# Attention of layer 0 reordered: maxima over 1024 scores, one PSUM ring of three slots

**Trace summary.** How to read it: one execution, slowest core, us unless ns; L and a number is a source line. 1 busy time by engine, 2 the same in 40 slices (tenths; PEclk the granted TensorE clock), 3 DMA queues, 4 the chain that set the end, 5 groups by cost and what they waited for, 6 DMA issues and landing times. The chain is left out here.

```text
span 3815.5 us, 72850 instructions
## 1 busy us (share of the span) xinstructions
PE 3389.0 (89%) x29386; PEld 2046.4 (54%) x29584; DVE 2083.9 (55%) x2904; ACT 1601.7 (42%) x1585; POOL 1308.6 (34%) x1061
## 2 busy tenths in 40 slices
PE   6999967788877888889879999999999999979995
PEld 3444423444444444445457766776677667754442
DVE  5666657787877888788213544264326432551123
ACT  4232316766766767667222333233323332321113
POOL 4010117888877888889200011001100110010001
PEclk9999988999999999999989999999999999989997
DMA  5333231112123121221577677767766776636697
GB/s 201 130 149 121 100 141 48 57 46 106 53 89 112 46 96 62 90 90 38 203 245 288 250 231 246 270 263 233 262 237 259 247 258 243 228 111 215 218 325 256
DMA packets 233707, 654.63 MB, mean 172 GB/s; under 512 B 23156, under 2 KB 111860, under 8 KB 205736
## 3 DMA queue, kind: packets, MB, share of 16 engines
q1 hardware_dynamic: 203440, 537.44, 40.8%
q0 software_dynamic: 29584, 112.21, 7.7%
q10 hardware_dynamic: 360, 0.37, 0.0%
HBM read 479.69 MB, written 169.86 MB: 170 GB/s over the span
## 5 line engine op out<-in xcount | busy, mean ns | idle before, releaser
L590 POOL TENSOR_TENSOR exp_lo<-exp 128x1024 bf16<-128x1024 f32 x512 | 1014.9, 2009 | 214.6 <-ACT exp L849 213.8
L904 DVE TENSOR_REDUCE max_parts<-ps_s 128x1 f32<-128x512 f32 x1024 | 655.5, 683 | 202.5 <-PE ps_s L684 179.9
L849 ACT ACTIVATE exp<-ps_x,score_scale 128x1024 f32<-128x1024 f32 x512 | 559.2, 1109 | 131.1 <-PE ps_x L706 122.8
L1271 PE MATMUL ps_x<-x_pair,w_qkv_high 128*128 128x512 f16 x1536 | 461.5, 382 | 33.6 <-ACT k_relu_t L1402 17.6
L1302 PE MATMUL ps_x<-rows_of_x,tap_band 64*64 64x256 f32 x7680 | 425.0, 378 | 0.9 <-issue 0.9
L684 PE MATMUL ps_s<-k_int,q_int 128*128 128x512 bf16 x915 | 323.5, 401 | 101.8 <-DVE max_parts L904 69.1
L1497 DVE STREAM_TRANSPOSE conv<-conv_of_x 128x1024 f32<-128x1024 f32 x96 | 184.9, 1927 | 396.6 <-ACT conv_of_x L1431 394.6
L1485 DVE STREAM_TRANSPOSE rows_of_x<-qkv 128x1024 f32<-128x1024 f32 x96 | 190.3, 1982 | 375.4 <-ACT qkv L1389 261.4
L706 PE MATMUL ps_x<-q_int,k_int 128*128 128x512 bf16 x935 | 299.5, 395 | 89.3 <-ACT x_high_stage L824 41.2
L1302 PEld LDWEIGHTS ps_x<-rows_of_x,tap_band 64*64 64x64 f32 x7680 | 310.2, 132 | 112.4 <-issue 2.8
L722 PE MATMUL ps_o<-v_int,exp 128*128 128x65 bf16 x4096 | 327.3, 196 | 41.0 <-DVE o_t L935 35.1
(11 more groups left out here) (159 smaller groups left out, 4979.7 us busy)
## 6 DMA issues: line engine op xcount, KB each, us to landing
x_pair<-x_high SPq DMA_DIRECT2D x96, 1024.0 KB, 5.0
x_pair<-x_low SPq DMA_DIRECT2D x96, 1024.0 KB, 8.2
tap_band<-tap_table_scr SPq DMA_DIRECT2D x384, 170.0 KB, 3.4
qk_scr<-qkv_stage SPq DMA_DIRECT2D x64, 512.0 KB, 2.6
k_relu_t_scr<-k_relu_t POOLq DMA_DIRECT2D x64, 512.0 KB, 7.2
k_relu_t_back<-k_relu_t_scr SPq DMA_DIRECT2D x64, 512.0 KB, 7.8
rows_of_x<-att_high_scr SPq DMA_DIRECT2D x32, 1024.0 KB, 5.9
rows_of_x<-att_low_scr SPq DMA_DIRECT2D x32, 1024.0 KB, 8.4
```

The costliest lines, as they stand in the source:

```text
L590: nc.gpsimd.tensor_tensor(ex_lo[j][:], ex[j][:], ex[j][:].bitcast(BF16)[:, 1::2], ALU.subtract).then_inc(lo_made, 1)
L849: nc.scalar.activation(ex[j][:], flat(xslot(b, key, first)[:]), ACT.Exp, scale=keep["score_scale"][:]).then_inc(x_evac, 1)
L904: nc.vector.tensor_reduce(part[h % 2][:, u // 2, u % 2:u % 2 + 1], ps_s[u % 2][:], AX.X, ALU.max).then_inc(s_max, 1)
L1271: last = nc.tensor.matmul(slot(key)[:, half, :], wt[u % 2][:, t, :], xt[m % 2][:, t, half * HALF:(half + 1) * HALF], start=(t == 0 and i = ...
```

**Old kernel.**

| | before |
|---|---|
| median of 3 runs | 3819.6 us (3814.95 to 3820.2) |
| profiled execution | 3817.63 us, span 3815.5 us |
| TensorE busy, of the span | 3389.0 us (89%) |
| VectorE | 2083.9 us (55%) |
| ScalarE | 1601.7 us (42%) |
| GpSimd | 1308.6 us (34%) |

**Task.**

```python
q, k, v = jnp.split(qkv, 3, axis=1)          # 8 samples x 8 heads, 64 channels each, T = 1024
q, k, v = fake_quant(q), fake_quant(k), fake_quant(v)      # 8 bits, one scale per tensor
w = jnp.einsum('bct,bcs->bts', q * scale, k * scale)
w = jax.nn.softmax(w.astype(jnp.float32), axis=-1)
a = jnp.einsum('bts,bcs->bct', w, v).reshape(b, c, T)
a = jnp.einsum('oc,bct->bot', proj_w, a) + proj_b[None, :, None]
x = xf + a
```

**Modification.** The maximum of a row is taken by one instruction over both halves, straight into the place where its pieces are made; the second step over the parts is gone. `ps_s` is gone too: the blocks of maxima go through the ring `ps_x`, which has three slots instead of two, in one order with the rest. The slot of a projection is freed by VectorE's residual (`y_made`) and no longer by ScalarE's high part, which has a counter of its own and comes one block later. VectorE normalises ahead of the maximum at j = 3. The pairs of q and k have two buffers each, and their two conversions to integers are made at j = 3 and 5 instead of both at 3. The last sample's outputs are staged in the buffers of the exponentials, without waits for stores.

```diff
-    AHEAD = 8
+    AHEAD = 4
+    RING = 3
+    INTS = (3, 5)
-        ps_s = [... psum_tensor(f"ps_s{i}", [P, HALF], FP32) for i in range(2)]
-        ps_x = [... psum_tensor(f"ps_x{i}", [P, 2, HALF], FP32) for i in range(2)]
+        ps_x = [... psum_tensor(f"ps_x{i}", [P, 2, HALF], FP32) for i in range(RING)]
+        def block_of(h, j):
+            i = j + AHEAD
+            return ("max", h + 1, i) if i < NB else ("max", h + 2, i - NB)
         def order(first, last):
...
-                    seq += [("st", h, j)] + after(h, j, first, last)
+                    seq.append(("st", h, j))
+                    if not (last and block_of(h, j)[1] >= HEADS0):
+                        seq.append(block_of(h, j))
+                    seq += after(h, j, first, last)
...
+                def free_key(b, key, first):        # tensor: what frees a slot
+                    if key[0] == "proj":
+                        pe.wait_ge(y_made, 8 * (b - 1) + key[1] + 1)
+                    elif key[0] == "max":
+                        pe.wait_ge(s_max, 64 * b + 8 * key[1] + key[2] + 1)
+                    else:
+                        pe.wait_ge(x_evac, emptied(b, key, first))
...
                             for key in after(h, j, first, last):        # scalar
-                                elif key[0] == "proj":
-                                    high(b - 1, key[1])
...
+                            if not first and j == 4 and h > 0:
+                                high(b - 1, h - 1, xh[(h - 1) % 2][:], ys[(h - 1) % 2][:])
...
-                def maxima(b, h, u):        # vector
-                    dve.wait_ge(s_ready, 128 * b + 16 * h + u + 1)
-                    nc.vector.tensor_reduce(part[h % 2][:, u // 2, u % 2:u % 2 + 1], ps_s[u % 2][:], AX.X,
-                                            ALU.max).then_inc(s_max, 1)
-                def max_of_parts(b, h):
-                    dve.wait_ge(s_max, 128 * b + 16 * h + 16)
-                    nc.vector.tensor_reduce(rests[h % 2][:, :, 0], part[h % 2][:], AX.X, ALU.max, negate=True)...
+                def maxima(b, h, i, slot):
+                    dve.wait_ge(s_ready, 64 * b + 8 * h + i + 1)
+                    nc.vector.tensor_reduce(rests[h % 2][:, i, 0:1], flat(slot[:]), AX.X, ALU.max, negate=True).then_inc(s_max, 1)
...
-                            for half in halves(b, h, j, last):
-                                maxima(*half)
-                            if j == 3:
...                                  max_of_parts, normalise, then residual_low and residual
+                            if j == 3 and not (first and h == 0):
+                                normalise(8 * b + h - 1, ph, n_turn)
+                            key = block_of(h, j)
+                            if key in keys(b, first):
+                                maxima(*head(b, key[1]), key[2], xslot(b, key, first))
+                            for key in after(h, j, first, last):
+                                if key[0] == "proj":
+                                    residual(b - 1, m, xnum(b, key), xslot(b, key, first), ys[m % 2][:], True)
+                            for m in lows(h, j, first):        # j = 6
+                                residual_low(b - 1, m, xl[m % 2][:], ys[m % 2][:], xh[m % 2][:])
```

More of the change, by code:

```diff
@@ L466, in attention0 @@
         ex_lo = [sb(f"exp_lo{j}", [P, N], BF16) for j in range(NB)]
-        part = [sb(f"max_parts{i}", [P, NB, 2]) for i in range(2)]
         rests = [sb(f"max_rests{i}", [P, NB, MROWS]) for i in range(2)]
@@ L476, in attention0 @@
         xl = [sb(f"x1_low_stage{i}", [P, HALF], FP16) for i in range(2)]
-        ps_s = [ctx.enter_context(nc.psum_tensor(f"ps_s{i}", [P, HALF], FP32)) for i in range(2)]
-        ps_x = [ctx.enter_context(nc.psum_tensor(f"ps_x{i}", [P, 2, HALF], FP32)) for i in range(2)]
+        ps_x = [ctx.enter_context(nc.psum_tensor(f"ps_x{i}", [P, 2, HALF], FP32)) for i in range(RING)]
         ps_o = ctx.enter_context(nc.psum_tensor("ps_o", [P, 2, HALF], FP32))
@@ new lines, in order @@
+                    seq += after(h, j, first, last)
+            return seq
+        begin = [("max", 0, i) for i in range(NB)] + [("rows", -1)] + [("max", 1, i) for i in range(AHEAD)]
+        seq_first, seq_mid, seq_last = order(True, False), order(False, False), order(False, True)
+        gap = -len(seq_mid) % RING
+        seq_mid = [("gap", i) for i in range(gap)] + seq_mid
+        seq_last = [("gap", i) for i in range(gap)] + seq_last
+        START = (len(begin) + len(seq_first)) % RING
@@ L532, in xpos, with keys @@
+        for_x = lambda seq: [k for k in seq if k[0] not in ("max", "gap")]
+        by_act = lambda seq: [k for k in for_x(seq) if k[0] != "proj"]
+        XPER, EPER = len(for_x(seq_mid)), len(by_act(seq_mid))
+        XMISS, EMISS = XPER - len(for_x(seq_first)), EPER - len(by_act(seq_first))
+        def keys(b, first=False):
+            return seq_first if first else seq_last if isinstance(b, int) and b == B - 1 else seq_mid
         def xpos(b, key, first=False):
-            if first:
-                return 1 + at_first[key]
@@ L535, in xpos, with emptied @@
-            return 1 - MISSING + (at_last if isinstance(b, int) and b == B - 1 else at_mid)[key]
+            return (1 if first else 1 - XMISS) + for_x(keys(b, first)).index(key)
         def xnum(b, key, first=False):
             return xpos(b, key, True) if first else b * XPER + xpos(b, key)
+        def emptied(b, key, first=False):
+            n = by_act(keys(b, first)).index(key) + 1
+            return 1 + n if first else b * EPER + 1 - EMISS + n
         def xslot(b, key, first):
-            return ps_x[xpos(b, key, first) % 2]
@@ L552, in samples, with lows, head @@
             body(B - 1, (B - 1) % 2, False, True)
[L554 to L561, removed]
+        def lows(h, j, first):
+            if first or h == 0:
+                return []
+            return [h - 1] if j == 6 else [7] if j == 7 and h == 7 else []
+        tail = [(t[:, 0:HALF], t[:, HALF:3 * HALF // 2].bitcast(FP16), t[:, 3 * HALF // 2:N].bitcast(FP16)) for t in ex]
+        def head(b, h):
+            return (b, h) if h < HEADS0 else (b + 1, h - HEADS0)
         def flat(t):
@@ L575, in _ @@
                 nc.gpsimd.memset(zero_rows[:], 0.0)
-                for buf in (qf, kf):
+                for buf in qf + kf:
                     nc.gpsimd.memset(buf[:, N:WIDE], 0.0)
@@ L617, in load_pair @@
                 def load_pair(b, hp, g):
[L619 to L622, removed]
+                    i = hp % 2
+                    if not (isinstance(g, int) and g < 2):
+                        sp.wait_ge(q_int, 4 * (g - 1))
+                    sp.dma_start(qf[i][:, 0:N], io["qk_scr"][bass.ds(b, 1), hp].rearrange("a p n -> p (a n)")).then_inc(q_in[i], 16)
+                    sp.dma_start(kf[i][:, 0:N], io["qk_scr"][bass.ds(b, 1), 4 + hp].rearrange("a p n -> p (a n)")).then_inc(q_in[i], 16)
                 def load_v(b):
@@ L673, in _, with scores @@
             def _(pe):
[L674 to L678, removed]
+                def scores(b, h, i, slot):
+                    if i == 0:
                         pe.wait_ge(q_int, 16 * b + 4 * (h // 2) + 2 * (h % 2) + 2)
@@ L681, in scores, with free_x, rows @@
                             pe.wait_ge(rows_cleared[(h + 1) % 4], 16 * (2 * b + (h - 3) // 4 + (1 if (h + 1) % 4 else 0)))
[L682 to L694, removed]
+                    for half in range(2):
+                        last = nc.tensor.matmul(slot[:, half, :], qa[h % 4][:, i * P:(i + 1) * P],
+                                                ka[h % 4][:, half * HALF:(half + 1) * HALF], start=True, stop=True)
+                    last.then_inc(s_ready, 1)
+                def free_key(b, key, first):
[5 more added lines that the diff above has]
+                        pe.wait_ge(x_evac, emptied(b, key, first))
+                def free_x(b, key, first):
+                    seq = keys(b, first)
+                    i = seq.index(key) - RING
+                    while i >= 0 and seq[i][0] == "gap":
+                        i -= RING
+                    if i >= 0:
+                        free_key(b, seq[i], first)
+                    elif not first:
+                        free_key(b - 1, seq_mid[i], False)
+                    elif begin[i][0] == "rows":
+                        pe.wait_ge(x_evac, 1)
+                    else:
+                        free_key(0, begin[i], True)
+                def rows(b, h, slot):
                     pe.wait_ge(split_max, 8 * b + h + 1)
@@ L701, in shifted @@
                 def shifted(b, h, j, first):
-                    n, slot = xnum(b, ("st", h, j), first), xslot(b, ("st", h, j), first)
-                    free_x(n)
+                    slot = xslot(b, ("st", h, j), first)
+                    free_x(b, ("st", h, j), first)
                     for half in range(2):
@@ L725, in weigh, with turn @@
```

(121 more changed lines are left out.)

94 lines of the change are left out of this document (45 added, 49 removed).

**Effect.** Change in run time: -1.6%.

The changed kernel takes 3758.1 us (median of 4 runs, 3750.05 to 3761.86) against 3818.7 us before: 60.6 us less, a ratio of 0.9839 with a 95% interval of 0.9822 to 0.9856. The forecast was 3690 us: the direction held and the time lies inside the range, but of the 129 us forecast only 60.6 came. In the traces the attention lasts until about 1878 us before (not 1760, as said above) and 1823 us after, so 55 us of the gain lie in it.

What follows compares the result with a forecast made beforehand. GpSimd's work was taken to bound an attention head at some 16.3 us. Heads were to go from 20.1 to 17.8 us, 2.3 us over 56 heads, 130 us off, giving 3690 us, range 3630 to 3770.

Steps and rivals of the forecast that it cites:

- the maxima matter less: Layer 0 attention, VectorE: two maxima of 683 ns become one instruction, estimated at 1.15 to 1.25 us.
- The chain behind the projection: Attention heads: residual, high part, PSUM slot, then exponentials in ScalarE's order; taking it apart saves 2.3 us over 56 heads, 130 us.
- ScalarE's wait for the residual: Before ScalarE makes the high part: 135.5 us in 44 waits, 3.1 us each, named as the stall while GpSimd runs dry.
- VectorE fall to 15 us a head: VectorE's own work in the steady part of attention, from 16.2 to about 15 us a head through single-instruction maxima.
- GpSimd's floor: Attention: GpSimd's 512 remainders of 2009 ns stay, so a head takes at least some 16.3 us; reaching it gives 210 us.
- the 17.8 forecast: Expected time in us of a steady attention head after the change, down from 20.1, with TensorE as full.
- The way to the other side: Shared slots let long VectorE steps delay scores, 0.6 us a block over 512 blocks; slower had chance 0.05.
- the old stall: About 3.8 us a steady attention head shared by GpSimd, TensorE and VectorE; staying gives about 3990 us, going 3860.

**Why the prediction had the direction right and the size wrong.**

The forecast was 3690 us; measured were 3758 us, 60.6 us less than before instead of 129.

**The main cause of the gain is the maximum taken in one step on VectorE.** The forecast said that the maxima matter less. With each maximum taken by two instructions again the changed kernel took 3796.3 us: 38 of the 60.6 us hang on that one step. A steady head with a projection, counted on GpSimd's first max-piece instruction, which comes once a head, took 19.6 us before, 18.4 after the change and 19.4 with that step undone. VectorE's maxima then took 42 us more, and nearly all of it showed. VectorE's ordered list holds TensorE up: after the change TensorE's weight loads for the scores that ScalarE needs next wait 108.8 us for maxima. The chain behind the projection, for which the forecast booked 130 us, is worth less: with the slot freed by the high part again the kernel took 3781.9 us, 24 us more. With the normalisation put back behind the maximum it took 3777.8 us, 20 us more; 15 us of that lie in the first two samples, and in steady heads it made next to no difference (109.7 us for six heads of one sample, 110.5 with the change). The three add to 82 us; they are not independent shares, since each was undone alone. What the third slot alone is worth, and the low part of an output piece made three blocks later, no run shows.

**The step that failed** is the reading of ScalarE's wait for the residual (the projection plus its bias and the layer's input, summed by VectorE; 135.5 us, 3.1 us a head) as stall that goes when the chain goes. In the trace before, about half of that wait (76 of 148.6 us over 48 waits) passed while TensorE was still busy with the projection itself, 3.5 us in every head, behind which the next scores stand in any case; about a quarter was VectorE still at earlier work, above all the low part of an earlier piece, and a quarter the residual. Put back in the changed kernel, the wait came to 168.7 us and cost only 24. The residual wait vanished with the change, and the wait for scores grew from 112.4 to 247.9 us. In a window of fixed length an engine's idle time falls only by what its busy time rises (ScalarE's from 761 to 800 of 1150 us), so such sums tell where a wait went, not what it cost. A wait is put down to the instruction that came last, not to all that ran while it lasted.

**Was the projection's place what was left?** Splitting it around the next scores did not help: the kernel took 3762.5 us and GpSimd waited 130.6 us for exponentials instead of 130.9. The split also held the residual back, so what a better place would be worth is not shown. With maxima over half the scores only, the kernel took 3707.2 us, 51 us less, which confirms VectorE's part; but 270 us of its work went for that, and a head came down only to 17.7 us, with GpSimd 96% busy.

**The load of the engines was read from an average.** The forecast had VectorE fall to 15 us a head; in undisturbed heads it is 16.2, down from 17.2 (68.83 us over four heads of 79.81 us before). The average behind the forecast, 16.2 before, mixed in heads at the turns of samples, which hold less of VectorE's work (12.6 to 15.1 us each). GpSimd's floor was mis-sized in the same way: 16.8 us in undisturbed heads before and 16.9 after, not 16.3. The 1219 ns of one maximum was as estimated.

**The average head hid the turns.** The forecast spread 20.1 us over all heads and took 2.3 off each of the 56 with a projection. Inside one sample six heads went from 19.6 to 18.4 us each (117.5 to 110.5 together): the level comes near the 17.8 forecast, but the drop is 1.2 us (1.4 over five samples). The two at the turn went from 42.7 to 44.8 us, and six turns together from 253 to 264. The first sample, for which the forecast booked nothing, gave 10.7 us. At a turn ScalarE waits up to 6.4 us for the third pair of q and k, loaded behind x and v. With that load put first the kernel took 3731.1 us, 27 us less than the change: the largest piece of the missing 68 us that a run recovered with all the work still done. It is time that stood in the kernel before too, and that the change had not touched.

**The way to the other side**, that VectorE's long steps hold up the shared ring, is real as a mechanism (108.8 us of waits), but did not outweigh the gain. Its prices do not follow from the forecast's own terms: 0.6 us over 512 blocks is 307 us, which gives about 4127 us with the old stall kept and 3997 with it gone, not 3990 and 3860. What stays open is how much of the rest of the shortfall, about 40 us, is VectorE, TensorE or GpSimd, which are 88%, 86% and 92% busy in an undisturbed head.

**What to carry to other kernels.**

Before a wait is booked as gain, look at what the engines ran during it: if the work is still ahead of the next step on the same engine's list, only what lies behind that work can go. Where three engines are over 80% busy, as here, the value of a microsecond is not the same both ways: 42 us added to VectorE cost 38, 270 us removed paid 51. And take a head's time from single heads, also when a run undoes a step: an average over turns and steady parts has no one stall behind it, and a difference of 20 us can lie in two samples alone.

**What the runs showed of the hardware.**

VectorE's steps differ in how far they stretch beside a GpSimd that is busy 92% of the time. The trace after, by tile (duration ns, min/median/max):

```profile
L959 DVE TENSOR_REDUCE max_rests<-ps_x x512: 1206/1224/1227, 559.8 to 1753.9; 128x1 f32<-128x1024 f32 x171
```

```profile
L935 DVE TENSOR_SCALAR q_pair<-q_pair,q_low,q_high x32: 806/2237/2385, 555.4 to 1699.1; 128x1026 f32<-128x1026 f32 x32
```

```profile
L975 DVE TENSOR_TENSOR x_low_stage<-y_stage,x_high_stage x56: 681/1242/2431, 751.1 to 1778.2; 128x512 f16<-128x512 f32 x56
```

The maxima from PSUM never vary; the clamp of a pair and the low part, both from and to SBUF, take up to 3.0 and 3.6 times their shortest. The median clamp of q went from 1183 ns before to 2237 ns after.

The Trainium skill says (SBUF — State Buffer, Who interferes with whom) that VectorE and GpSimd share one pair of ports: a VectorE instruction in a two-port mode, which a tensor_scalar can enter, and GpSimd shut each other out for a whole instruction, an instruction with two inputs from SBUF contends with a GpSimd instruction that reads SBUF, and a tensor_reduce on trn2 never contends. The spreads of the maxima and of the low part agree with it; whether the clamp runs in a two-port mode no run shows, and none took GpSimd's work away.
